# Attention: the product with the values split into query halves, single score banks, four banks for maxima

### What is the reference?

```python
def _L1_attn_ref(x, wq, bq, wk, bk, wv, bv, wo, bo):
    EMBED_DIM = 256
    NUM_HEADS = 16
    HEAD_DIM = EMBED_DIM // NUM_HEADS
    SCALE = EMBED_DIM ** (-0.5)
    b, t, d = x.shape          # 4, 1024, 256
    h, hd = (NUM_HEADS, HEAD_DIM)
    q = (x @ wq + bq).reshape(b, t, h, hd).transpose(0, 2, 1, 3)
    k = (x @ wk + bk).reshape(b, t, h, hd).transpose(0, 2, 1, 3)
    v = (x @ wv + bv).reshape(b, t, h, hd).transpose(0, 2, 1, 3)
    scores = jnp.einsum('bhqd,bhkd->bhqk', q, k) * SCALE
    probs = jax.nn.softmax(scores, axis=-1)
    attn = jnp.einsum('bhqk,bhkd->bhqd', probs, v)
    attn = attn.transpose(0, 2, 1, 3).reshape(b, t, d)
    return attn @ wo + bo

x = x + _layernorm(_L1_attn_ref(_layernorm(x, axis=-1), ...), axis=-1)
```

### What was edited?

The score tile of two banks becomes two tiles of one bank, one for each head: three such banks stand in place of two double ones, and the exponential is taken for each head by itself (512 columns). The bank that this frees becomes a fourth one for the maxima. The product with the values is split by queries: columns 0 to 255 of all four heads in the even slot, columns 256 to 511 in the odd slot, and it now stands behind the slot's maxima. The exponentials have eight buffers of 512 columns in place of four of 1024. The counts of the semaphores follow.

```diff
--- before.py
+++ after.py
@@ -1701,14 +1701,14 @@
         M2 = [sb(f"M2{n}", [P, 2, 2, AT, HALVES]) for n in range(2)]
         MP = [sb(f"MP{n}", [P, 4 * AT]) for n in range(2)]
         SHF = [sb(f"SHF{n}", [4 * AT, P], F32R) for n in range(2)]
-        PBUF = 4
-        PB = [sb(f"PB{n}", [P, 2 * GROUP]) for n in range(PBUF)]
+        PBUF = 8
+        PB = [sb(f"PB{n}", [P, GROUP]) for n in range(PBUF)]
         OS = sb("OS", [P, GROUP])
         RS = sb("RS", [P, GT, 4])
         ATT = sb("ATT", [P, AT, D])
         ATTT = [sb(f"ATTT{n}", [P, D]) for n in range(2)]
-        NR, NM = 2, 3
-        RING = [pb(f"RING{n}", [P, 2 * GROUP]) for n in range(NR)]
+        NR, NM = 3, 4
+        RING = [pb(f"RING{n}", [P, GROUP]) for n in range(NR)]
         MRING = [pb(f"MRING{n}", [P, GROUP]) for n in range(NM)]
         PO = pb("PO", [P, GROUP])
 
@@ -1751,7 +1751,7 @@
         ring += [("SH", 0)]
         for p in range(SLOTS_ALL + TAIL):
             if p < SLOTS_ALL:
-                ring += [("S", p)]
+                ring += [("S", p, e) for e in range(2)]
             if p + MLEAD < MTILES * BATCH * QUADS:
                 mring += [("M", p + MLEAD, e) for e in range(2)]
             for name in extra_units(p):
@@ -1795,7 +1795,7 @@
                 sp.wait_ge(qk_out, 16 * QK_DMAS * HALVES * (b + 1))
                 if b:
                     last = (b - 1) * BSLOTS + (quad + 1) * QSLOTS - 1
-                    sp.wait_ge(ring_read, seat["S", last] + 1)
+                    sp.wait_ge(ring_read, seat["S", last, 1] + 1)
                 else:
                     sp.wait_ge(ones_set, 2)
                 c = slice(2 * quad, 2 * quad + 2)
@@ -2063,13 +2063,14 @@
             unit(("SH", 0))
             for p in range(SLOTS_ALL + TAIL):
                 if p < SLOTS_ALL:
-                    if p >= PBUF:
-                        a.wait_ge(pv_done, (p - PBUF) // 2 + 1)
-                    A.activation(PB[p % PBUF][:, :], take("S", p)[:, :], ACT.Exp, scale=SCALE
-                                 ).then_inc(ring_read, 1)
+                    if p >= PBUF // 2:
+                        a.wait_ge(pv_done, (p // 2 - PBUF // 4) * 2 + 2)
+                    for e in range(2):
+                        A.activation(PB[(2 * p + e) % PBUF][:, :], take("S", p, e)[:, :],
+                                     ACT.Exp, scale=SCALE).then_inc(ring_read, 1)
                 n, k = divmod(p - VLAG + 1, OSLOTS)
                 if k == 0 and 0 < n <= BATCH * QUADS * HALVES:
-                    a.wait_ge(pv_done, n * AT)
+                    a.wait_ge(pv_done, n * 2 * AT)
                     if n > 1:
                         a.wait_ge(m_full, mseat["OT", (n - 2) // HALVES, (n - 2) % HALVES] + 1)
                     A.activation(OS[:, :], PO[:, :], ACT.Copy).then_inc(o_read, 1)
@@ -2168,30 +2169,28 @@
                 quad, g, kt, pair = q % QUADS, r // OSLOTS, r // 2 % AT, r % 2
                 if r == 0:
                     pe.wait_ge(sh_in, 32 * (q + 1))
-                bank = put("S", p)
                 for e in range(2):
                     rows = slice(64 * e, 64 * e + SROW + 1)
-                    ins = T.matmul(bank[:, e * GROUP:(e + 1) * GROUP],
-                                   KS[rows, 2 * quad + pair, kt * P:(kt + 1) * P],
-                                   QS[rows, 2 * quad + pair, g * GROUP:(g + 1) * GROUP],
-                                   start=True, stop=True)
-                ins.then_inc(ring_full, 1)
-
-            def with_values(step):
+                    T.matmul(put("S", p, e)[:, :],
+                             KS[rows, 2 * quad + pair, kt * P:(kt + 1) * P],
+                             QS[rows, 2 * quad + pair, g * GROUP:(g + 1) * GROUP],
+                             start=True, stop=True).then_inc(ring_full, 1)
+
+            def with_values(step, x):
                 q, kt = step // (HALVES * AT), step % AT
                 b, quad = divmod(q, QUADS)
-                read("S", 2 * step + 1)
+                read("S", 2 * step + 1, 1)
                 if 2 * step % BSLOTS == 0:
                     pe.wait_ge(v_ready, (b + 1) * AT)
                 if kt == 0:
                     pe.wait_ge(o_read, step // AT)
                 for j in range(4):
                     head = quad * 4 + j
-                    ins = T.matmul(PO[32 * j:32 * j + VW, :],
+                    cols = slice(x * 256, (x + 1) * 256)
+                    ins = T.matmul(PO[32 * j:32 * j + VW, cols],
                                    VS[b][:, kt, head * VW:(head + 1) * VW],
-                                   PB[(2 * step + j // 2) % PBUF][:, j % 2 * GROUP:
-                                                                  (j % 2 + 1) * GROUP],
-                                   start=(kt == 0), stop=(kt == AT - 1))
+                                   PB[(4 * step + j) % PBUF][:, cols],
+                                   start=(kt == 0 and x == 0), stop=(kt == AT - 1 and x == 1))
                 ins.then_inc(pv_done, 1)
 
             for g in range(HALVES):
@@ -2205,10 +2204,10 @@
             for p in range(SLOTS_ALL + TAIL):
                 if p < SLOTS_ALL:
                     scores(p)
-                if p % 2 and VLAG <= p < SLOTS_ALL + VLAG:
-                    with_values((p - VLAG) // 2)
                 if p + MLEAD < MTILES * BATCH * QUADS:
                     maxima(p + MLEAD)
+                if VLAG <= p < SLOTS_ALL + VLAG:
+                    with_values((p - VLAG) // 2, p % 2)
                 for name in extra_units(p):
                     unit(name)
 
```

### What did one profiled run look like?

One profiled execution on the slowest core, in us unless ns is written; L12 is line 12 of the kernel. 1 busy time (PEld: TensorE's weight loads), 2 busy tenths in 40 slices (PEclk: granted clock), 3 DMA queues, 4 the chain that ended last, 5 costly groups with the idle time before them and its releaser, 6 DMA issues. The chain is left out here.

```text
span 3021.5 us, 38411 instructions
## 1 busy us (share of the span) xinstructions
PE 2463.9 (82%) x11680; PEld 1438.4 (48%) x11705; DVE 1505.1 (50%) x3211; ACT 1119.6 (37%) x1859; POOL 772.9 (26%) x994
## 2 busy tenths in 40 slices
PE   7999999999769899137999999999996507999990
PEld 4666656666635677124533333333322504666650
DVE  4545445444631233656688788788751501222226
ACT  3323333333212121223467667666675101111112
POOL 2333323333243233233300110110203172111112
PEclk9999999999689999668999999999998558999995
DMA  8920000000221222417212112121100421111114
GB/s 221 175 1 0 0 0 0 0 0 0 58 74 54 67 87 87 135 61 156 109 23 43 22 28 38 22 43 22 22 2 8 163 98 54 45 45 45 45 45 167
DMA packets 136082, 171.34 MB, mean 57 GB/s; under 512 B 37944, under 2 KB 107928, under 8 KB 135960
## 3 DMA queue, kind: packets, MB, share of 16 engines
q1 hardware_dynamic: 122936, 134.48, 19.7%
q0 software_dynamic: 13056, 35.73, 3.3%
HBM read 92.24 MB, written 78.00 MB: 56 GB/s over the span
## 5 line engine op out<-in xcount | busy, mean ns | idle before, releaser
L1952 DVE TENSOR_REDUCE at_M<-at_MRING 128x1 f32<-128x512 f32 x1024 | 640.5, 683 | 205.3 <-PE at_MRING L2161 204.7
L2068 ACT ACTIVATE at_PB<-at_RING 128x1024 f32<-128x1024 f32 x512 | 518.3, 1024 | 205.4 <-PE at_RING L2174 198.6
L2161 PE MATMUL at_MRING<-at_KS,at_QS 48*128 48x512 f32 x1024 | 347.2, 482 | 79.4 <-DVE at_M L1952 59.1
L2161 PEld LDWEIGHTS at_MRING<-at_KS,at_QS 48*128 48x128 f32 x1024 | 140.2, 187 | 398.5 <-DVE at_M L1952 336.8
L2174 PE MATMUL at_RING<-at_QS,at_KS 49*128 49x512 f32 x1024 | 283.0, 450 | 17.0 <-ACT at_PB L2068 10.1
L2190 PE MATMUL at_PO<-at_PB,at_VS 128*17 128x512 f32 x2048 | 277.1, 614 | 0.2
L1319 ACT ACTIVATE ex_SG<-ex_PGA 128x176 f32<-128x176 f32 (+1 forms) x146 | 66.7, 457 | 527.1 <-PE ex_PGA L1369 527.1
L1342 DVE TENSOR_TENSOR ex_HH<-ex_SG,ex_PUP 128x176 f32<-128x176 f32 (+1 forms) x146 | 74.7, 512 | 365.9 <-PE ex_PUP L1369 365.9
L1369 PE MATMUL ex_PGA<-moe_WU,ex_XT 128*128 x584 | 203.2, 471 | 18.0 <-issue 10.2
L1409 PE MATMUL ex_PY<-moe_WD,ex_HT 128*128 (+1 forms) x864 | 211.0, 380 | 0.0
L1369 PE MATMUL ex_PUP<-moe_WU,ex_XT 128*128 x584 | 194.3, 456 | 0.0
(11 more groups left out here) (258 smaller groups left out, 3975.6 us busy)
## 6 DMA issues: line engine op xcount, KB each, us to landing
ex_XG<-routed_rows SPq DMA_DIRECT2D x160, 128.5 KB, 2.1
routed_rows<-mb_EMPTY SPq DMA_DIRECT2D x80, 256.0 KB, 8.0
cb_GY<-expert_rows SPq DMA_DIRECT2D x32, 512.0 KB, 5.0
at_QS<-qk_rows SPq DMA_DIRECT2D x96, 128.0 KB, 4.4
at_KS<-qk_rows SPq DMA_DIRECT2D x96, 128.0 KB, 7.1
qk_rows<-at_HI SPq DMA_DIRECT2D x16, 512.0 KB
qk_rows<-at_LO SPq DMA_DIRECT2D x16, 512.0 KB
moe_WU<-in_up SPq DMA_DIRECT2D x8, 1024.0 KB
```

Of the source, the lines that this page charges most:

```text
L1952: V.tensor_reduce(M2[q % 2][:, e, pair, qt, half:half + 1], MRING[u % NM][:, :], AX.X, ALU.max).then_inc(m_read, 1)
L2068: A.activation(PB[p % PBUF][:, :], take("S", p)[:, :], ACT.Exp, scale=SCALE).then_inc(ring_read, 1)
L2161: T.matmul(mput("M", w, e)[:, :], QS[rows, 2 * quad + pair, qt * P:(qt + 1) * P], KS[rows, 2 * quad + pair, half * GROUP:(half + 1) * GROU ...
```

### How long did it take before?

| | before |
|---|---|
| median of 3 runs | 3051.15 us (3027.15 to 3051.3) |
| the profiled execution | 3023.24 us, span 3021.5 us |
| TensorE matmul busy | 2463.9 us (82%) |
| VectorE busy | 1505.1 us (50%) |
| ScalarE busy | 1119.6 us (37%) |

### What was expected?

The prediction took neither TensorE nor VectorE as full, each waiting on the other in turn, with VectorE nearly gapless after the change. Two thirds of 147 us idle, about 98, off 3051 gave 2953 us (tail and lead-in cancelling), range 2890 to 3020.

### What happened to the run time?

Change in run time: -4.0%.

| | before | after |
|---|---|---|
| median, first set of runs | 3051.23 us (3027.15 to 3059.61) | 2926.14 us (2923.16 to 2928.61) |
| median, second set, another time | 3026.23 us (3024.69 to 3030.54) | 2923.95 us (2919.85 to 2930.55) |
| the profiled execution | 3023.24 us | 2926.03 us |

The ratio is 0.960, with a 95% interval of 0.955 to 0.966, in the first set, and 0.967 (0.965 to 0.969) in the second. The two profiled executions differ by 97 us. The kernel before took between 3014 and 3060 us over all its runs, so the 125 us of the first set contain some 25 us that belong to those runs of before and not to the change. The change itself is worth about 100 us.

A forecast was written before the change was run, and what follows sets the result against it.

The forecast's parts named there:

- The two wait on each other in turn: Attention stage, each 2.92 us step of two slots: VectorE runs dry 0.45 us, then TensorE waits 0.30 us for a bank.
- No TensorE work is added; a half costs about 0.5 us.: Values in the attention stage: limited by columns, so half of the 1.05 us block costs about 0.5 us.
- The prediction's slower case: Half blocks of values take as long as full ones: about 0.1 us a slot over 512 slots, 3100 us; slower 0.07.
- VectorE's idle time is the ceiling, a third of it stays, about 98 us saved.: Attention stage, 1500 to 2200 us: VectorE's 146.8 us idle before maxima caps the gain; two thirds, about 98 us, saved.
- ScalarE: two exponentials cost 1.20 instead of 1.02 us a slot, and its closeness keeps some gaps.: Attention stage, 428 slots: 75 us more ScalarE work, to about 510 us, close under VectorE's 533.4 us; some gaps stay.
- The tail: Last 60 or so slots, without maxima, where ScalarE sets the pace: up to 60 x 0.17, 10 us, come back.
- The lead-in: Stretch ahead of the main attention stretch: with more banks it may win the same as the tail gives back, 10 us.

### Why was the prediction right, and where its steps were off?

The main cause of the gain is the split of the values. Before, TensorE ran the four heads' values as one block of about 1 us in every second slot; VectorE emptied its three banks of maxima meanwhile and ran dry, and right afterwards TensorE waited for VectorE. Two kernels with the new banks differ in the split alone, with the values ahead of the maxima in both: with whole blocks the stretch with maxima (from the first exponential to the last maximum) took 722 us, with half blocks 661 us. On the old banks, the split and its place behind the maxima took the kernel to 0.973 of the time before; the whole change to 0.967. The new banks with the block left whole gave 1.011: they took 15 us off that stretch and lost 39 us behind it, at a lower clock. A whole block moved behind the maxima was not run.

- **"The two wait on each other in turn", and the split ends it.** Right. TensorE's waits for VectorE in the stretch with maxima went from 55.4 us to none. The larger part isn't shown as a wait. Before, a step of two slots took TensorE 2.92 us: 0.99 us for the values, 0.58 us for one pair of maxima and one pair of scores, and 1.35 us for the second pair of each. In that second part the two maxima were issued 0.69 us apart, the second one after a wait for a bank (0.30 us). The lines of before:

```profile
1799.95 1.05 PE L2190 MATMUL at_PO<-at_PB,at_VS 128*17 128x512 f32 x8
1800.94 0.50 PE L2161 MATMUL at_MRING<-at_KS,at_QS 48*128 48x512 f32 x2
...
1801.52 0.40 PE L2161 MATMUL at_MRING<-at_KS,at_QS 48*128 48x512 f32 x1
...
1802.21 0.50 PE L2161 MATMUL at_MRING<-at_KS,at_QS 48*128 48x512 f32 x1 [0.30 <-DVE at_M L1952]
...
1802.22 0.72 PE L2174 MATMUL at_RING<-at_QS,at_KS 49*128 49x512 f32 x2
...
1802.87 1.05 PE L2190 MATMUL at_PO<-at_PB,at_VS 128*17 128x512 f32 x8
```

After the change a pair of scores and a pair of maxima take 0.67 us unbroken, so about 0.68 us a step came back there. The unbroken part before had been quicker, 0.58 us, so 0.09 us of it went again. The two matmuls of a pair use different rows of the array. The Trainium skill, in "TensorE: Matmul & The Clock Gate", Part 3 on packing small matmuls, says that small matmuls on different tiles of the array run concurrently. The trace agrees: behind the wait, the late maximum and the two scores, three matmuls, took 0.66 us (1802.21 to 1802.87), as long as four in pairs.
- **"No TensorE work is added; a half costs about 0.5 us."** Off in size. A half takes 0.56 us, so two halves take 1.12 us where the whole block took 0.99: 0.13 us more a step, over 256 steps about 33 us that the change pays. The prediction's slower case, that a half takes as long as the whole block, would have been 0.5 us more for each half; measured are 0.06 to 0.07. The account of a regular step is then 0.68 - 0.09 - 0.13, so 0.46 us, from 2.92 to 2.46.
- **"VectorE's idle time is the ceiling, a third of it stays, about 98 us saved."** The number held: 50.9 of 152.5 us stayed (the prediction's 146.8 us ends at 2200 us, short of the last maximum), and the stretch became 104 us shorter. The reason given for it did not, so that part is luck. The third was left for ScalarE's closeness, and it stayed at the ends of a batch, between transposes, output projections and layer norms (10.3 us idle of 80 there; in the regular step 2.3 of 100). Nor is VectorE the engine that sets the pace afterwards: with its maxima cut to half the columns, 338 us of work instead of 562, the kernel took 2924 us as before the cut. TensorE needs 1.24 us a slot, VectorE 2 x 0.62 us; that the two are equal is why VectorE's idle time named the right gain.
- **"ScalarE: two exponentials cost 1.20 instead of 1.02 us a slot, and its closeness keeps some gaps."** Off in size. A pair takes 1.08 to 1.09 us, because two passes of 597 ns overlap by about 0.11 us; ScalarE's busy time rose from 1.02 (436.1 / 428) to 1.09 us a slot (491.1 / 452). The Trainium skill, "ScalarE: Activation LUTs", in the section on the cost of table loads, gives an overlap of about 93 ns for activations back to back. This trace has 104 to 114 ns. One exponential for both heads or two made little difference while there were maxima: 660 us for that stretch with one on the old banks, 656 us with two, both with three maxima banks.
- **The tail (the last 60 or so slots, without maxima), up to 10 us given back because ScalarE sets the pace there.** It gave back 7 us, for another reason. At most 2 of them come from the exponentials by head: with one exponential for two heads and the values split, the tail took 75 us, after the change 77, before 70. The other 5 came with the split; after the change TensorE was busy 74.3 of 76 us there, ScalarE 66.3. The lead-in won nothing.
- **The fourth bank** was a part of the change to which the prediction gave no number of its own. It is worth about 1%: with three maxima banks and all else changed the ratio was 0.977. It covers the layer norms, where three banks let TensorE stand for up to 1.33 us and its clock fell. Putting the half blocks ahead of the maxima cost about 1% as well, at full clock.
- **The clock** has no term in the prediction. It was 0.97 over the stretch with maxima before and 0.99 after. By that, 3% of 737 us and 1% of 633 us, some 16 of the 104 us may be the clock's, an estimate from above, since TensorE was not full before. In the regular stretch it was 1.00 in both, and there the change gave 153 maxima in 100 us instead of 134. At these rates the 904 maxima of the stretch take 591 us instead of 675, so 84 of the 104 us, again an estimate, owe nothing to the clock; the other 20 lie at the start and at the ends of the batches.

How the 23 us that the fourth bank is worth in the stretch divide was not measured apart. By an estimate, TensorE's waits for VectorE with three banks were 6.7 us and the clock's shortfall from 1.00 in windows of 20 us adds up to 12 us.

### What carries over to other kernels?

Where one engine fills banks for another in program order, look for the longest block of other work between two fills: if the banks hold less than that block lasts, cut the block and spread it. More banks taken from another ring, which then ran short, won nothing in the regular step here; one more bank was worth 1% only behind the cut, where irregular work came between. Read the gain from both engines' times for a step, not from the idle time of the hungry one alone: the engine that fed it may be full as soon as the waits go. Count what the cut itself costs (here 0.13 us for each block that is cut in two) and what a pair of concurrent matmuls loses when a wait falls between its halves.

### What did the runs show of the hardware that was not expected?

- The granted clock of TensorE fell to its lower level (0.50 of full speed, 1.2 GHz) behind small waits. With the values split but three maxima banks it fell right behind a wait of 1.33 us. With the new banks and the block of values left whole, behind the last maximum, TensorE waited 0.51 us in each step of 2.65 us and was busy 13.2 of 16 us; the clock then fell and was 0.56 on average from 2240 to 2300 us, and the tail took 108 instead of 70 us. The windows of that kernel:

```profile
2220.00:2236.00 16.00, 13.17 (x74) 3.81 (x73) 0.00 (x0) 12.53 (x25) 0.00 (x0) 1.00 0.01 3
2240.00:2300.00 60.00, 54.64 (x192) 14.53 (x188) 1.37 (x4) 31.70 (x61) 0.00 (x0) 0.56 0.00 0
```

- The maximum over 512 columns took 0.62 us in an unbroken run, and over 256 columns 0.38 us (two in 0.76 us), so half the columns are 61% of the time.
